# Sixteen coupling matmuls summed by one reduction in a recurrent Runge-Kutta stage, and attention sums issued in two blocks

### What is the reference?

```python
x = x + L0(x, cond, ...)      # 16-head attention over T=128 channels, 8 batches, 256 positions
x = x + L1(cond, x, ...)      # GRU, 128 steps: r, z, n gates, h = (1 - z) * n + z * h
x = x + L2(cond, cond, x, coupling, bias)
x = x + L3(x, cond, ...)      # one-head attention

# L2: 128 steps in sequence, state q, p of [8 batches, 256]
def derivative(q, p, drive):
    dq = q - q ** 3 / 3.0 - p + drive + jnp.tanh(q) @ coupling.T + bias
    dp = EPSILON * (q + ALPHA - BETA * p)
    return dq, dp
# a step (DT = 0.01): dq1, dp1 at (q, p); dq2 at (q + DT/2 dq1, p + DT/2 dp1);
# dq3 at (q + DT/2 dq2, ...); dq4 at (q + DT dq3, ...)
# q = clip(q + DT/6 (dq1 + 2 dq2 + 2 dq3 + dq4), -20, 20), p likewise
```

### Which lines change?

The state is kept as r = q / UNIT, where UNIT is the factor of the stage, so that the sum of a stage needs no scale. The coupling product goes to three groups of PSUM columns: two take the matmuls (a matmul of zeros opens them; parts 0 and 1 of tanh go through one matmul of 16 columns together, so 16 matmuls follow the tanh instead of 24), and VectorE writes the rest of the new state to the third (`slot`). One `tensor_reduce` over the three groups gives the new state. The linear terms are rearranged over VectorE, GpSimd and ScalarE. The GRU's matmuls are cut 18 and 18 instead of 24 and 12. GpSimd reads two inputs in place instead of copying them. The sigmoid's table is loaded before the GRU's input products are written out. The attention's 8 weighted-sum matmuls are issued as four and four, two iterations apart, and what follows them is moved back by one iteration.

```diff
-COPY, TURN, NORM = 3, 5, 5
+COPY, TURN, NORM = 4, 6, 6
+UNIT = (STEP[3], STEP[0], STEP[1], STEP[2])
+COUPLE_AT, COUPLE_GAP = 240, 240
-GRU_CUT = 4
+GRU_CUT = 3
...
-        gh_bank, couple_ps = bank[2], psum[:, 0:2, 0:B]
+        gh_bank = bank[4]
+        couple_ps = psum[:].rearrange("p a n -> p (a n)")[:, COUPLE_AT:COUPLE_AT + 3 * COUPLE_GAP]
+        couple_ps = couple_ps.rearrange("p (g s) -> p g s", g=3)[:, :, 0:HALF * B].rearrange("p g (o b) -> p g o b", o=HALF)
+        slot = couple_ps[:, 2, :, :]
...
         def pe_couple(pe, n):
 
+            pe.wait_ge(r_ready, n)
+            nc.tensor.matmul(couple_ps[:, 0:2, :, :], cpl_parts[:, 0, 0, 0:P], zeros[:].rearrange("p (g o b) -> p g o b", g=2, o=HALF),
+                             start=True, stop=False)
             pe.wait_ge(t_ready, n)
-            for g in range(PARTS):
-                if g == 1:
-                    pe.wait_ge(t_rest_ready, n)
-                if g == 2:
-                    pe.wait_ge(t_part3_ready, n)
-                for w in range(PARTS - g):
-                    for o in range(HALF):
-                        for k in range(HALF):
-                            mm = nc.tensor.matmul(couple_ps[:, o, :], cpl_parts[:, w, k, P * o:P * o + P], t_up[:, g, k, :],
-                                                  start=(g == 0 and w == 0 and k == 0), stop=(g == 2 and k == HALF - 1))
+            for o in range(HALF):
+                for k in range(HALF):
+                    nc.tensor.matmul(couple_ps[:, 0, o, :], cpl_parts[:, 2, k, P * o:P * o + P], t_up[:, 0, k, :],
+                                     start=False, stop=False)
+            pe.wait_ge(t_rest_ready, n)
+            for w in (1, 0):
+                for o in range(HALF):
+                    for k in range(HALF):
+                        nc.tensor.matmul(couple_ps[:, 0:2, o, :], cpl_parts[:, w, k, P * o:P * o + P], t_up[:, 0:2, k, :],
+                                         start=False, stop=False)
+            pe.wait_ge(t_part3_ready, n)
+            for o in range(HALF):
+                for k in range(HALF):
+                    mm = nc.tensor.matmul(couple_ps[:, 1, o, :], cpl_parts[:, 0, k, P * o:P * o + P], t_up[:, 2, k, :],
+                                          start=False, stop=(o == HALF - 1 and k == HALF - 1))
             mm.then_inc(couple_ready, 1)
...
-        def dve_next_q(dve, step, to):
-            nc.vector.scalar_tensor_tensor(to[:], couple_ps, step, base[:], ALU.mult, ALU.add).then_inc(q_ready, 1)
+        def dve_slot(dve, n, e, i):
+            dve.wait_ge(cub_ready, n)
+            dve.wait_ge(lin_ready[e - 1], i + 1)
+            nc.vector.scalar_tensor_tensor(slot, cub[:], -UNIT[e - 1] / 3.0, lin[e - 1][:], ALU.mult, ALU.add).then_inc(slot_ready, 1)
+
+        def dve_next_r(dve, n, to):
+            dve.wait_ge(slot_ready, n)
+            dve.wait_ge(couple_ready, n)
+            nc.vector.tensor_reduce(to[:], couple_ps.rearrange("p g o b -> p o b g"), AX.X, ALU.add).then_inc(r_ready, 1)
...
         def dve_rk(dve, i, more, more2):
 
             n = 4 * i + 1
-            dve.wait_ge(drive_half_ready, i + 1)
-            dve.wait_ge(p_ready, n)
-            nc.vector.scalar_tensor_tensor(lin_dp[:], pv[0][:], -STEP[0], drive_half[:], ALU.mult, ALU.add).then_inc(lin_dp_ready, 1)
+            dve.wait_ge(r_clipped, i + 1)
+            dve.wait_ge(drive_less_ready, i + 1)
+            nc.vector.scalar_tensor_tensor(lin[0][:], qr[0][:], 1.0 / 3.0, drive_less[:], ALU.mult, ALU.add).then_inc(lin_ready[0], 1)
             dve_t_rest(dve, n)
-            dve.wait_ge(lin_dp_ready, i + 1)
-            nc.vector.tensor_tensor(lin[:], lin_dp[:], qe[0][:], ALU.add)
-            dve_cub(dve, n, qe[0])
+            dve_p(dve, 1, i, pv[1]).then_inc(p_ready, 1)
             dve_t_part3(dve, n)
...
+            dve_cub(dve, n, 1)
+            nc.vector.scalar_tensor_tensor(mix1[:], qr[0][:], -1.0 / 3.0, drive[:], ALU.mult, ALU.add).then_inc(mix1_ready, 1)
+            dve_slot(dve, n, 1, i)
+            nc.vector.scalar_tensor_tensor(sixth[:], qr[0][:], 1.0 / 6.0, drive[:], ALU.mult, ALU.add).then_inc(sixth_ready, 1)
+            dve_p_part(dve, 2, n + 1)
+            dve_next_r(dve, n, qr[1])
 
             n = 4 * i + 2
...
+            dve.wait_ge(r_ready, n)
+            dve_p(dve, 2, i, pv[2]).then_inc(p_ready, 1)
             dve_t_rest(dve, n)
-            dve_cub(dve, n, qe[1])
+            dve_cub(dve, n, 2)
             dve_t_part3(dve, n)
-            dve.wait_ge(cub_ready, n)
-            dve_base(dve, STEP[1])
+            dve_p_part(dve, 3, n + 1)
+            dve_slot(dve, n, 2, i)
+            dve.wait_ge(p_diff_ready, i + 1)
+            nc.vector.scalar_tensor_tensor(p_sum[:], pv[2][:], 2.0, p_diff[:], ALU.mult, ALU.add).then_inc(p_sum_ready, 1)
             if more:
                 dve_gru_sum(dve, i + 1)
-            dve.wait_ge(base_ready, n)
-            dve_next_p(dve, STEP[1], pv[0], pv[2]).then_inc(p_ready, 1)
-            dve.wait_ge(couple_ready, n)
-            dve_next_q(dve, STEP[1], qe[2])
+            dve_next_r(dve, n, qr[2])
...
+            dve_p(dve, 4, i, p_raw).then_inc(p_raw_ready, 1)
+            dve.wait_ge(mix4_ready, i + 1)
+            nc.vector.scalar_tensor_tensor(lin[3][:], qr[3][:], 2.0, mix4[:], ALU.mult, ALU.add).then_inc(lin_ready[3], 1)
+            dve_t_rest(dve, n)
+            dve_cub(dve, n, 4)
+            dve_t_part3(dve, n)
+            dve.wait_ge(p_raw_ready, i + 1)
+            nc.vector.tensor_scalar(pv[0][:], p_raw[:], CLAMP - P_SHIFT, -CLAMP - P_SHIFT, ALU.min, ALU.max).then_inc(p_ready, 1)
+            dve_slot(dve, n, 4, i)
             if more2:
                 dve_h_rest(dve, i + 2)
...
+                dve.wait_ge(h_rest_ready, i + 3)
                 dve_h_part3(dve)
...
+            dve_next_r(dve, n, r_raw)
+            dve.wait_ge(r_ready, n + 1)
+            nc.vector.tensor_scalar(qr[0][:], r_raw[:], CLAMP / UNIT[0], -CLAMP / UNIT[0], ALU.min, ALU.max).then_inc(r_clipped, 1)
...
         def pool_drive(pool, t, odd):
 
-            pool.wait_ge(x_now_ready, t + 1)
             pool.wait_ge(h_ready, t + 1)
-            nc.gpsimd.tensor_tensor(x2[odd][:], x_now[:], hst[:, 0, :, :], ALU.add).then_inc(x2_ready, 1)
+            nc.gpsimd.tensor_tensor(x2[odd][:], xs[:, t, :, :], hst[:, 0, :, :], ALU.add).then_inc(x2_ready, 1)
             pool.wait_ge(x2_ready, t + 1)
             nc.gpsimd.tensor_tensor(drive[:], x2[odd][:], bias16[:], ALU.add).then_inc(drive_ready, 1)
...
+            pool.wait_ge(drive_ready, t + 1)
+            pool.wait_ge(p_ready, 4 * t + 1)
+            nc.gpsimd.tensor_tensor(drive_less[:], drive[:], pv[0][:], ALU.subtract).then_inc(drive_less_ready, 1)
...
         def pool_rk(pool, i, odd, more):
 
...
+            pool.wait_ge(lin_ready[0], i + 1)
+            nc.gpsimd.tensor_tensor(third[:], lin[0][:], pv[0][:], ALU.add).then_inc(third_ready, 1)
+            pool.wait_ge(third_ready, i + 1)
             pool.wait_ge(p_ready, 4 * i + 2)
+            nc.gpsimd.tensor_tensor(lin[1][:], third[:], pv[1][:], ALU.subtract).then_inc(lin_ready[1], 1)
             nc.gpsimd.tensor_tensor(p_diff[:], pv[1][:], pv[0][:], ALU.subtract).then_inc(p_diff_ready, 1)
...
             if more:
-                pool_gru_inputs(pool, i + 1)
                 pool_gru_gates(pool, i + 1)
...
+            pool.wait_ge(mix3_ready, i + 1)
+            pool.wait_ge(p_ready, 4 * i + 4)
+            nc.gpsimd.tensor_tensor(mix4[:], mix3[:], pv[3][:], ALU.subtract).then_inc(mix4_ready, 1)
+            if more:
                 pool_gru_h(pool, i + 1)
...
@@ the attention
                 r, step = divmod(n - PV_BEHIND, GROUP)
-                if 0 <= r < NGROUP and step == 0:
-                    weighted(r)
+                if 0 <= r < NGROUP and step in (0, 2):
+                    weighted(r, step // 2)
```

More of the change, by code:

```diff
@@ L133, in build @@
         z_new = sb("z_new", [P, HALF, B])
-        gi_n = sb("gi_n", [P, HALF, B])
-        x_now = sb("x_now", [P, HALF, B])
         x2 = [sb(f"x2_{k}", [P, HALF, B]) for k in range(2)]
         tst = sb("tst", [P, PARTS, HALF, B])
-        q_raw = sb("q_raw", [P, HALF, B])
-        q3_psum = bank[3][:, 0:HALF * B].rearrange("p (k b) -> p k b", k=HALF)
-        qe = [sb("q1", [P, HALF, B]), sb("q2", [P, HALF, B]), q3_psum, sb("q4", [P, HALF, B])]
+        zeros = sb("zeros", [P, 2 * HALF * B], BF16)
+        r_raw = sb("r_raw", [P, HALF, B])
+        qr = [sb(f"r{e}", [P, HALF, B]) for e in range(1, 5)]
         pv = [sb(f"p{e}", [P, HALF, B]) for e in range(1, 5)]
         p_raw = sb("p_raw", [P, HALF, B])
+        p_part = [sb(f"p_part{e}", [P, HALF, B]) for e in range(1, 5)]
         sq = sb("sq", [P, HALF, B])
         cub = sb("cub", [P, HALF, B])
[L147 to L156, removed]
+        lin = [sb(f"lin{e}", [P, HALF, B]) for e in range(1, 5)]
+        drive, drive_less = sb("drive", [P, HALF, B]), sb("drive_less", [P, HALF, B])
```

(148 more changed lines are left out.)

62 lines of the change are left out of this document (11 added, 51 removed).

### What did one profiled run look like?

The page is one execution under the profiler, slowest core; times in us unless marked ns, Lnnn a source line. Parts: engine busy times, 40 slices in busy tenths (PEclk is TensorE's granted clock), DMA queues, the critical chain, the costliest instruction groups (busy, mean ns, idle before and its releaser), DMA issues.

```text
span 975.0 us, 48752 instructions
## 1 busy us (share of the span) xinstructions
PE 741.2 (76%) x18376; PEld 597.1 (61%) x18376; DVE 799.9 (82%) x5679; ACT 427.7 (44%) x2049; POOL 466.4 (48%) x2213
## 2 busy tenths in 40 slices
PE   4577777877777777777777777777777777777797
PEld 1322323346767677767677777777777777777574
DVE  5667766019999999999999999999999999999466
ACT  2346666344444444444444444444444444444321
POOL 6422222026565656565656565655565656565100
PEclk9779999585555555555555555555555555555799
DMA  8233100000000000000000000000000000000000
GB/s 227 81 100 96 46 4 5 1 1 3 5 4 5 4 4 4 4 4 4 3 5 4 4 4 4 4 5 3 5 4 4 4 4 4 5 4 4 1 17 28
DMA packets 9955, 17.59 MB, mean 18 GB/s; under 512 B 3450, under 2 KB 6328, under 8 KB 9592
## 3 DMA queue, kind: packets, MB, share of 16 engines
q1 hardware_dynamic: 8456, 13.03, 4.8%
q10 hardware_dynamic: 1264, 1.44, 0.4%
HBM read 4.62 MB, written 1.26 MB: 6 GB/s over the span
## 4 chain that ended last, share of the span: by engine, by line
DVE 63%; PE 14%; ACT 13%; issue 6%; SPq 2%; DMA 2%; ACTq 1%; POOL 0%; POOLq 0%; DVEq 0%
DVE tst L666 8%; DVE tst L670 7%; DVE cub L675 6%; DVE base L683 5%; ACT tst L500 5%; DVE u L661 4%; DVE p L686 4%; PE psum L1068 4%; DVE gsum L655 4%; ACT rz L482 3%; PE psum L1131 2%; DVE q L689 2%; DVE p_raw L686 2%; DVE lin_dp L696 2%; ACT pt L571 2%
## 5 line engine op out<-in xcount | busy, mean ns | idle before, releaser
L958 PE MATMUL psum<-tst,cpl_parts 128*128 128x8 bf16 x12288 | 412.6, 169 | 155.7 <-ACT tst L500 155.4
L958 PEld LDWEIGHTS psum<-tst,cpl_parts 128*128 128x128 bf16 x12288 | 371.3, 105 | 188.9 <-ACT tst L500 188.0
L942 PE MATMUL psum<-hst,whh_parts 128*128 128x24 bf16 (+2 forms) x4608 | 159.1, 174 | 7.1 <-DVE hst L651 2.7
L942 PEld LDWEIGHTS psum<-hst,whh_parts 128*128 128x128 bf16 x4608 | 143.6, 104 | 15.2 <-issue 6.0
L500 ACT ACTIVATE tst<-q 128x16 f32<-128x16 f32 x256 | 55.5, 217 | 176.4 <-DVE q L689 176.4
L666 DVE TENSOR_TENSOR tst<-tst 128x16 f32<-128x16 f32 x512 | 94.1, 184 | 29.2 <-ACT tst L500 19.7
L859 DVE TENSOR_REDUCE mx<-psum 128x2 f32<-128x512 f32 x128 | 85.4, 687 | 32.5 <-PE psum L1035 31.2
L670 DVE TENSOR_TENSOR tst<-tst 128x16 f32<-128x16 f32 x512 | 100.2, 196 | 0.0
L683 DVE SCALAR_TENSOR_TENSOR base<-cub,lin 128x16 f32<-128x16 f32 x512 | 86.1, 168 | 0.2
L503 ACT ACTIVATE sq<-q 128x16 f32<-128x16 f32 x384 | 78.6, 205 | 0.0
L360 POOL TENSOR_TENSOR lin_qd<-drive_half,q 128x16 f32<-128x16 f32 x128 | 28.5, 223 | 98.9 <-DVE q L773 98.5
(11 more groups left out here) (175 smaller groups left out, 1531.5 us busy)
## 6 DMA issues: line engine op xcount, KB each, us to landing
qs<-q_parts SPq DMA_DIRECT2D x48, 64.0 KB, 2.0
ks<-k_parts SPq DMA_DIRECT2D x48, 64.0 KB, 2.0
mask<-in_cond ACTq DMA_DIRECT2D x1, 1024.0 KB, 5.3
xn<-in_x SPq DMA_DIRECT2D x1, 1024.0 KB, 7.7
qs<-fill SPq DMA_DIRECT2D x2, 512.0 KB, 8.5
ks<-fill SPq DMA_DIRECT2D x2, 512.0 KB, 11.3
result<-qs SPq DMA_DIRECT2D x8, 128.0 KB, 1.7
whh<-in_L_cond_W_hh SPq DMA_DIRECT2D x1, 768.0 KB
```

The costliest lines, as they stand in the source:

```text
L942: mm = nc.tensor.matmul(gh_ps[:, j, 0:g, :], whh_parts[:, w, k, P * j:P * j + P], h_up[:, 0:g, k, :], start=(w == 0 and k == 0), stop=(w = ...
L958: mm = nc.tensor.matmul(couple_ps[:, o, :], cpl_parts[:, w, k, P * o:P * o + P], t_up[:, g, k, :], start=(g == 0 and w == 0 and k == 0), s ...
```

### What were the times without the change?

| what | value |
|---|---|
| median of 3 runs | 973.08 us (970.05 to 980.09) |
| the profiled execution | 976.91 us, span 975.0 us |
| busy share of the span: TensorE, VectorE, ScalarE, GpSimd | 76%, 82%, 44%, 48% |
| stretch 75 to 210 us (attention): busy TensorE, VectorE, ScalarE | 107.14, 69.83, 76.52 us of 135 |
| stretch 232 to 910 us (recurrent): busy TensorE, VectorE, ScalarE, GpSimd | 522.99, 633.45, 296.85, 399.29 us of 678 |
| granted TensorE clock in these two stretches | 0.90 and 0.50 of full speed |
| one step of the recurrent stage (the `q` of stage 3 at 501.06 and at 506.46 us) | 5.40 us |

### What happened to the run time?

The kernel now needs 1.2% more time.

The changed kernel takes 985.61 us (median of 4 runs, 979.67 to 992.75) against 971.64 us before (970.05 to 980.09). The ratio is 1.0118, 95% interval 1.0064 to 1.0172: slower, by little but clear of the spread, where 951 us was forecast. The profiled execution took 989.91 us, with a span of 987.8 us.

A forecast was written before the change was run, and what follows sets the result against it. VectorE and TensorE were taken as nearly co-critical in the recurrent stage. 0.15 us a step, 19 us in all, plus 2 us for the attention and 1 us for the table load took 973 to 951 us, range 930 to 970.

The forecast's parts named there:

- 0.15 us in each of the 128 steps: Recurrent stage: first stage gains about 0.10 us, second loses about 0.10, third gains about 0.10, fourth 0.05; 19 us in all.
- 3 us beside that stage: Outside the recurrent stage: 2 us from the attention's split weighted sums and 1 us from the earlier table load.
- TensorE and VectorE nearly co-critical: Recurrent stage, 128 steps of 5.40 us: fewer matmuls help only as far as VectorE lets them.
- The matmuls: 0.25 us removed, 0.10 given back to the wait for the second part of tanh: Coupling stages: 16 matmuls after tanh remove 0.25 us; the middle eight wait about 0.10 us for tanh's second part.
- The reduction takes about 0.20 us against 0.18: End of each stage: the closing reduction was estimated at about 0.20 us against 0.18 for the old operation.
- The step that failed: End of a stage: old matmuls ended 0.04 us before the next `q`; the prediction named no added wait before the reduction.
- The second stage: Second coupling stage: loses about 0.10 us, as `p_part`, `slot` and `p_sum` stand ahead of `gsum`, some 0.1 us each.
- The first and the third: First and third coupling stages: each gains about 0.10 us, the third as a stage bound by matmuls alone.
- the fourth: Fourth coupling stage: gains 0.05 us, with 38 VectorE operations a step instead of 42 and GRU matmuls split 18/18.
- GpSimd's chain as the way to the slow side: Recurrent stage: chain another 0.25 us later makes steps 5.50 us, kernel about 986; slower by over 1% had chance 0.10.
- The attention gains 2 us: Attention: weighted sums no longer come in one burst, with TensorE busy 107 of 135 us; given 2 us.
- The earlier table load gains 1 us: Sigmoid table loaded before the GRU's input products are written out; given 1 us.

### Why was the prediction wrong?

The prediction gave the change 0.15 us in each of the 128 steps of the recurrent stage, 19 us in all, and 3 us beside that stage, and so 951 us. The kernel got 1.2% slower (985.61 us against 971.64). The main cause is one thing that the sum did not hold: the reduction that closes each stage waits for two semaphores, and the wait for the matmuls, the later of the two, runs as an instruction of its own. It puts 0.11 us between the last matmul and the reduction where 0.04 us were. Swapping the two waits, nothing else, took the usual step from 5.40 to 5.21 us and the whole changed kernel to 959.5 us (ratio to the kernel before 0.9849, interval 0.9790 to 0.9909); 127 steps fell from 690.0 to 667.6 us. The separate instruction stayed, ahead of each reduction, but then held the wait for `slot`, which is satisfied earlier. Adding a satisfied wait to the old kernel, so that its wait for the matmuls became separate too, took its step from 5.40 to 5.58 us and the kernel to 1002.2 us (ratio 1.0268, interval 1.0240 to 1.0296). The same cost, shown in both directions. (The old kernel with the added wait written behind the one for the matmuls was not run.)

Point by point:

- *TensorE and VectorE nearly co-critical.* Borne out, with GpSimd as a third. With 16 instead of 24 matmuls in the old form (a part of the product left out), about 0.25 us of matmuls less in each of four stages, the step fell by 0.10 us only: three stages got shorter by 0.03 to 0.07 us, and the fourth longer by 0.08, because VectorE waited there for GpSimd's `hst` ahead of the split of tanh.
- *The matmuls: 0.25 us removed, 0.10 given back to the wait for the second part of tanh.* Nearly right: in the third stage the group went from 0.80 to 0.70 us, 0.10 net instead of 0.15.
- *The reduction takes about 0.20 us against 0.18.* Right, 0.20 to 0.21 us, and the next tanh starts 0.24 us after it begins, where it was 0.21. In the third stage the tanh itself then takes 0.20 us where it took 0.18, so the matmuls start 0.50 us after the closing operation instead of 0.45. This is why the third stage, forecast to gain 0.10 us, gained 0.05 (1.24 us instead of 1.29) even with the waits swapped.
- *The step that failed: the reduction starts as soon after the matmuls as the old operation did.* The prediction took over the 0.04 us without saying so. The diff showed two waits where one had been. With the 0.07 us that the runs showed since, for each stage that the matmuls end, about three of four, 0.2 us a step is to be added, which turns 0.15 us of gain into 0.05 of loss. Measured: steps of 5.40 us as before and more of the longer ones, 3.1 us lost over 127 steps. By stage the prediction's terms give about 1.29, 1.42, 1.19 and 1.35 us; measured were 1.38, 1.35, 1.31 and 1.36, and with the waits swapped 1.34, 1.33, 1.24 and 1.30.
- *The size of the rest.* With the waits swapped the usual step is 5.21 us and the average one 5.26, against 5.25 forecast; over 127 steps that is 19.3 us less than before, where 19 were forecast, and the kernel, at 959.5 us, is inside the forecast's 930 to 970. That the sum agrees so well is in part luck, as its terms were off in both directions. The second stage lost 0.01 to 0.03 us instead of 0.10, since operations that do not wait for each other follow at 0.08 to 0.09 us. The first and the third gained 0.05 each instead of 0.10, the fourth 0.10 instead of 0.05, and the longer steps, of which the sum had nothing, take back another 0.05 on average.
- *GpSimd's chain as the way to the slow side.* The prediction feared that `drive_less`, the input of the next step's first linear term, would land 0.25 us later than forecast and give 986 us. It did not happen: `drive_less` landed 0.24 us after the start of the operation that closes the step, where 0.4 was forecast, and 0.21 us before VectorE's `lin` started, and VectorE waited for it once in the whole kernel, for 0.6 us. That the 986 us are close to the 985.61 measured is chance.
- *The attention gains 2 us.* Not seen. Its weighted sums in two blocks, alone on the kernel before, gave a ratio of 1.0021, interval 0.9988 to 1.0055, which leaves room for a gain of 1.2 us at most.
- *The earlier table load gains 1 us.* Open, as no run moved it alone. From the last write of the GRU's input products to the first tanh it took 6.5 us before, with the load of 1.28 us in between, and takes 3.8 us now; but from that tanh to the first close it is 6.8 us instead of 5.1.

What made it slower rather than equal is settled in part. Without the attention's part of the change the ratio was 1.0058 (interval 1.0015 to 1.0102), with that part alone 1.0021; together 0.8%, inside the interval of the 1.2% measured. The changed kernel's profile closed its first step 9.1 us later than the profile before. Most of that is not the change's: with the two waits swapped, which changes nothing in the attention, the first close came 14.5 us earlier. The last score matmul of the attention came at 192.2 us in the one and at 181.2 in the other, with TensorE's clock granted at 0.66 and at 1.00 between 165 and 195 us. (The profile before had 0.60 there, but 14 score matmuls left after 175 us where the changed kernel's had 30.) Why the clock fell there in one execution and not in the other was not found, and that it makes up all of the 14.5 us is not shown.

The Trainium skill, page "VectorE: DVE Perf Modes", section "Rules for kernel authors", advises for chained VectorE operations to minimize their count, not their semaphores, and its section "The DRAIN you can't avoid" has an example in which a semaphore after each of eight copies costs nothing extra. Here that holds only in part: the change has 38 VectorE operations a step instead of 42 and lost; with the same 38 and the two waits swapped it won 1.5%; and one more wait ahead of each closing operation of the old kernel, at the old count of operations, cost 25 us over 127 steps. The page's example has one engine's operations alone; this wait ends on another engine's last result. The measurement decides here.

### What carries over to other kernels?

Where an operation closes a loop over several engines, count its waits and see in the trace which one becomes a separate instruction. In this kernel it was the one written last; write the wait that is satisfied last first, so that it rides on the operation. When a sum is made from rows, the gap between an operation and what releases it is a term like any other, and a diff that adds a wait changes it.

### What did the runs show of the hardware?

A separate wait that is released last costs 0.07 us (0.11 instead of 0.04 us from the last matmul to the start of a closing operation of VectorE), for a reduction as well as for a `scalar_tensor_tensor`. Its own row is only 0.02 us long; the rest stands as "issue" around it. Where VectorE's own work ends at about the same time it costs less: the second stage of the changed kernel, with `gsum` just ahead of the reduction, gained 0.02 us from the swap.

Matmuls with 16 columns came at the pace of those with 8, at a granted clock of 0.50 (1.2 GHz). With 8 columns 4 weight loads take 0.18 us and 24 take 0.72, which is 0.027 us for each one more and 0.29 us for 8; the 8 with 16 columns took 0.29. So two parts of tanh went through for the price of one.
